# A routed expert layer with a scan branch: the down product in plain float32, the shares applied to its result, W1 and W3 split ahead of the blocks

## The chip, the cores and the metric

The kernel runs on one core of a Trainium2 chip. The metric is the device time of one execution in microseconds (us); lower is better. The core has five instruction streams that run side by side and wait for each other through semaphores: PE (TensorE, matrix products), DVE (VectorE), ACT (ScalarE), POOL (GpSimd) and SP (which here only issues transfers).

## The reference, cut to what matters

`x` is 8 x 256 tokens of width 128. The layer normalises it and adds two branches to it, a scan along the 256 positions of each sequence and a mixture of 8 experts of which each token takes two.

```python
xn = _layernorm(x, axis=-1)
x = x + _L0_attn_ref(xn, Wf, Wi, Wh) + _L0_ffn_ref(xn, gate_w, w1, w3, w2)

def _L0_ffn_ref(x, gate_w, w1, w3, w2):
    logits = jnp.einsum('btd,de->bte', x, gate_w)
    probs = jax.nn.softmax(logits, axis=-1)
    expert_weights, expert_indices = jax.lax.top_k(probs, TOP_K)      # TOP_K = 2
    expert_weights = expert_weights / expert_weights.sum(-1, keepdims=True)
    out = jnp.zeros_like(x)
    for i in range(E):                                                # E = 8, F = 512
        wi = jnp.where(expert_indices == i, expert_weights, 0.0).sum(-1)
        h = jax.nn.silu(jnp.einsum('btd,df->btf', x, w1[i])) * jnp.einsum('btd,df->btf', x, w3[i])
        out = out + jnp.einsum('btf,fd->btd', h, w2[i]) * wi[..., None]
    return out
```

The share `wi` multiplies the result of the down product with `w2`. Since it is one number for each token, it may as well multiply `h` ahead of that product.

## The kernel before

**Head.** The tokens are loaded, normalised (`xn`), turned (`xnT`) and multiplied with the gate. A chain on DVE picks two experts for each token, counts tokens by expert and gives each token slot a place. 32 small products (L915) invert that list: `index` then says which token row stands in which slot of the NB = 39 blocks of 128 slots, each block with one expert. `xn` is written to device memory with each token's two shares as columns 128 and 129. POOL gathers a block's rows from there into `xg` (L393), ten blocks ahead.

**Blocks.** For block c, PE turns the gathered rows (`turn_x`, L939); ACT and DVE split the turned rows into a rounded part `xg_hi` and a rest `xg_lo`. The products with W1 and W3 (`up`, L931 to L933) each take three passes over 512 columns in the format float32r: high x high, high x low, low x high. ACT takes silu of the gate, DVE multiplies silu, share and up product into `hb` (L747). PE turns `hb` in four pieces (`turn_h`, L966); ACT rounds the turned piece into `hT_hi` (L526), DVE takes the rest into `hT_lo` (L755). The product with W2 (`down`, L980 and L982) goes over four pieces, each with two instructions: `hT_hi` against the high and low parts of W2 side by side (256 columns), and `hT_lo` against the high part (128 columns). DVE adds the two halves (L762) into `yb`, and POOL scatters `yb` to device memory (L399).

PE's order is written by hand: block c's turn has `turn_h(c-2)`, `down(c-3)`, on some turns the two transposes of a scan sequence (L990), `turn_x(c+1)`, then `up(c)`. The scan's steps stand beside the blocks on ACT and DVE, from block `FIRST = 5` on.

**Weights.** Each of W1, W3 and W2 comes in four pieces of two experts (512 KB, 1024 columns). A piece is loaded into `raw`, which is the low half of `split`; a high part is rounded from it (ACT at L431 for the first nine pieces, DVE at L698 for the last three), and POOL leaves the rest in place (L381, 12 pieces). POOL does five pieces ahead of the first gathers and seven behind the tenth gather. Since blocks stand in the order of their experts, PE waits at every fourth block for the experts that it needs by then; the numbers it waits for are read from `expert_no1` into registers at L1009, seven loads, ahead of the first block.

**Tail.** After the last scatter all slot results are read back from `y_rows` in eight loads, added to the base by DVE (L846) and stored.

Of the kernel before, what the change touches and what calls it, by code (L numbers as in the profile page):

```python
# [25 lines left out]
P = 128  # L26
# [5 lines left out]
LOOP = 4  # L32
# [19 lines left out]
def mixed_layer(nc, x, Wf, Wi, Wh, gate_w, w1, w3, w2, out):  # L52
# [21 lines left out]
    with ExitStack() as ctx:  # L74
# [60 lines left out]
        expert_no1 = sb("expert_no1", [1, NB], I32)  # L135
# [15 lines left out]
        hT_hi = sb("hT_hi", [P, 2, F], F32R)  # L151
        hT_lo = sb("hT_lo", [P, 2, F], F32R)
# [8 lines left out]
        xgT_ps, y_ps, h_ps = bank[5][:, 0:P], bank[6][:, 0:2 * P], bank[7][:, 0:S]  # L161

        hT_of = [hT_ps] * (NB - 1) + [gate_ps[NB % 2]]
        y_of = [y_ps] * (NB - 1) + [up_ps[NB % 2][:, 0:2 * P]]
# [19 lines left out]
        raw_in = [[sem(f"raw_in{m}_{g}") for g in range(E // 2)] for m in range(3)]  # L184
# [37 lines left out]
        hi_by_dve = sem("hi_by_dve")  # L222
        w1_lo_ready = sem("w1_lo_ready")
        up_split = sem("up_split")
        down_split = sem("down_split")
# [21 lines left out]
        hT_hi_ready = sem("hT_hi_ready")  # L247
        hT_lo_ready = sem("hT_lo_ready")
# [25 lines left out]
        FIRST = 5  # L274
# [11 lines left out]
        SPLIT_ORDER = (W1, W3, W2)  # L286
# [12 lines left out]
        def _(sp):  # L299

            def weights_in(m, g):

                experts = slice(2 * g, 2 * g + 2)
                dst = raw[:, piece(m, g)]
                if m == W2:
                    sp.dma_start(dst.rearrange("p (e c d) -> p e c d", e=2, c=FC),
                                 w2[experts].rearrange("e (c p) d -> p e c d", p=P)).then_inc(raw_in[m][g], 16)
                else:
                    sp.dma_start(dst.rearrange("p (e f) -> p e f", e=2),
                                 (w1, w3)[m][experts].rearrange("e p f -> p e f")).then_inc(raw_in[m][g], 16)  # L310
# [17 lines left out]
            for m in SPLIT_ORDER:  # L328
                weights_in(m, 3)
# [12 lines left out]
        def _(pool):  # L342
# [30 lines left out]
            def low_part(m, g):  # L373
                if g < 3:
                    pool.wait_ge(hi_by_act, 3 * g + SPLIT_ORDER.index(m) + 1)
                else:
# [673 lines left out]
```

## Time and profile before

| | |
|---|---|
| three timed runs | 177.26, 177.28 and 178.39 us, median 177.28 us |
| the profiled execution | 177.13 us, of which the span of the instructions is 175.3 us |
| PE, DVE, POOL, ACT busy | 144.5, 133.8, 107.5, 98.0 us |
| mean granted clock of PE | 0.919 of full |

The time of an execution has 1.8 us around the span that no engine's row covers. Busy shares are means over stages: about 40 us of head, some 119 us of blocks, and 16 us of tail.

### The profile page before, as it was taken

The page shows a single profiled execution, that of the slowest core. Times are in us where ns is not written, and L with a number is a line of the kernel's source. Part 1 is how long each engine was busy: PE and PEld are TensorE (multiplying, and loading weights), DVE is VectorE, ACT ScalarE, POOL GpSimd, SP SyncE. Part 2 cuts the span into 40 slices and gives each one's busy share as a digit, 9 for nine tenths or more (in the row PEclk, how much of TensorE's full clock was granted, in tenths as well). Part 3 has the DMA queues.
Part 4 walks back from the last instruction along what each step waited for, and adds up shares of the span by engine and source line. Part 5 has one row for each costly group of instructions (what it writes and reads, how often), then busy time and mean ns, then how long its engine had stood idle before and what let it go on. Part 6 is the DMA issues. An engine that isn't in the chain of part 4 may idle for free.

```text
span 175.3 us, 3547 instructions
## 1 busy us (share of the span) xinstructions
PE 144.5 (82%) x956; PEld 125.0 (71%) x956; DVE 133.8 (76%) x336; ACT 98.0 (56%) x188; POOL 107.5 (61%) x113
## 2 busy tenths in 40 slices
PE   2968999348994999999999999999999999983000
PEld 2747789326783878888888889898989898972000
DVE  1983689703679798998999989999899899972083
ACT  6089499922552647666676576666765767440000
POOL 5019960477999987777777777777777533335000
PEclk9999579855999999999999999999999999999655
DMA  5999679112100011211111111111233100001596
GB/s 147 315 337 347 173 235 346 39 46 60 31 4 0 4 30 44 66 46 57 53 45 60 49 51 58 49 53 53 45 56 56 45 34 15 30 17 49 183 337 198
DMA packets 14946, 16.93 MB, mean 97 GB/s; under 512 B 2289, under 2 KB 10481, under 8 KB 14801
## 3 DMA queue, kind: packets, MB, share of 16 engines
q1 hardware_dynamic: 11856, 10.51, 19.4%
q0 software_dynamic: 2496, 5.16, 10.8%
q10 hardware_dynamic: 576, 1.05, 1.6%
q8 instruction: 9, 0.15, 0.3%
q14 instruction: 9, 0.07, 0.1%
HBM read 12.04 MB, written 4.67 MB: 95 GB/s over the span
## 4 chain that ended last, share of the span: by engine, by line
PE 75%; DVE 7%; DMA 7%; issue 6%; SPq 1%; ACT 1%; POOL 1%; POOLq 0%; DVEq 0%
PE bank L980 13%; PE bank L931 11%; PE bank L933 10%; PE bank L932 10%; PE bank L966 9%; PE bank L856 6%; PE bank L982 5%; DMA split<-y_rows 3%; PE bank L939 3%; DMA xs<-in_L_attn_x_t_dram 3%; PE bank L868 3%; DVE xn L846 2%; PE bank L915 2%; PE bank L874 1%; DMA y_rows<-yb,index 1%
## 5 line engine op out<-in xcount | busy, mean ns | idle before, releaser
L399 POOL DMA_INDIRECT y_rows<-yb,index x39 | 38.8, 995 | 23.5 <-DVE yb L762 15.3
L393 POOL DMA_INDIRECT xg<-xn_rows,index x39 | 37.8, 969 | 19.2 <-issue 10.7
L980 PE MATMUL bank<-split,hT_hi 128*128 x156 | 41.0, 341 | 0.6 <-DVE yb L762 0.6
L526 ACT ACTIVATE hT_hi<-bank 128x512 fp32r<-128x512 f32 x39 | 23.3, 598 | 22.7 <-PE bank L966 22.7
L931 PE MATMUL bank<-split,xg_hi 128*128 x78 | 35.1, 450 | 0.0
L982 PE MATMUL bank<-split,hT_lo 128*128 x156 | 34.9, 224 | 0.0
L747 DVE SCALAR_TENSOR_TENSOR hb<-silu,slot_share,bank 128x512 f32<-128x512 f32 x39 | 29.0, 743 | 6.8 <-PE bank L933 5.0
L932 PE MATMUL bank<-split,xg_hi 128*128 x78 | 31.5, 403 | 0.0
L933 PE MATMUL bank<-split,xg_lo 128*128 x78 | 31.4, 403 | 0.0
L520 ACT ACTIVATE silu<-bank 128x512 f32<-128x512 f32 x39 | 23.3, 596 | 14.2 <-PE bank L933 14.0
L755 DVE TENSOR_TENSOR hT_lo<-bank,hT_hi 128x512 fp32r<-128x512 f32 x39 | 26.9, 690 | 5.1 <-ACT hT_hi L526 3.9
L980 PEld LDWEIGHTS bank<-split,hT_hi 128*128 128x128 f32 x156 | 29.5, 189 | 0.9 <-issue 0.8
L982 PEld LDWEIGHTS bank<-split,hT_lo 128*128 128x128 f32 x156 | 30.0, 192 | 0.0
L381 POOL TENSOR_TENSOR split<-split 128x1024 fp32r<-128x1024 f32 x12 | 28.2, 2374 | 1.9 <-DVE xn L585 1.2
L966 PE MATMUL bank<-ident,hb 128*128 128x128 f32 x156 | 23.5, 273 | 2.6 <-DVE hT_lo L755 2.6
L966 PEld LDWEIGHTS bank<-ident,hb 128*128 128x128 f32 x156 | 19.1, 140 | 8.5 <-issue 3.7
L856 PE MATMUL bank<-ident,ones 128*128 128x256 bf16 x115 | 18.4, 333 | 8.0 <-issue 4.9
L856 PEld LDWEIGHTS bank<-ident,ones 128*128 128x128 bf16 x115 | 13.5, 120 | 11.5 <-issue 8.1
L933 PEld LDWEIGHTS bank<-split,xg_lo 128*128 128x128 f32 x78 | 15.1, 194 | 3.8
L514 ACT ACTIVATE xg_hi<-bank 128x128 fp32r<-128x128 f32 x39 | 10.5, 270 | 13.0 <-PE bank L939 13.0
L931 PEld LDWEIGHTS bank<-split,xg_hi 128*128 128x128 f32 x78 | 15.8, 202 | 2.2 <-issue 0.2
L762 DVE TENSOR_REDUCE yb<-bank 128x128 f32<-128x256 f32 x39 | 16.2, 415 | 0.9 <-PE bank L982 0.9
(116 smaller groups left out, 187.5 us busy)
## 6 DMA issues: line engine op xcount, KB each, us to landing
split<-in_L_ffn_w_dram SPq DMA_DIRECT2D x12, 512.0 KB, 7.0
xn_rows<-xn SPq DMA_DIRECT2D x1, 1040.0 KB, 5.2
xs<-in_L_attn_x_t_dram SPq DMA_DIRECT2D x4, 256.0 KB, 3.7
split<-y_rows SPq DMA_DIRECT2D x4, 256.0 KB, 5.8
split<-y_rows ACTq DMA_DIRECT2D x4, 256.0 KB, 6.2
out_dram<-xn SPq DMA_DIRECT2D x4, 256.0 KB, 2.6
xg<-xn_rows,index POOLq DMA_INDIRECT x39, 2.6
y_rows<-yb,index POOLq DMA_INDIRECT x39, 2.3
```

Source lines behind the costliest of these rows:

```text
L381: done = nc.gpsimd.tensor_tensor(split[:, LO, piece(m, g)], raw[:, piece(m, g)], split[:, HI, piece(m, g)].bitcast(F32), ALU.subtract)
L393: nc.gpsimd.indirect_dma_start(xg[:, j, :], None, xn_rows, bass.IndirectOffsetOnAxis(ap=index[:, b, 0:1], axis=0)).then_inc(gathered[j], 16)
L399: nc.gpsimd.indirect_dma_start(y_rows, bass.IndirectOffsetOnAxis(ap=index[:, b, 1:2], axis=0), yb[:, b % AHEAD, :], None).then_inc(scatter ...
L747: nc.vector.scalar_tensor_tensor(out=hb[:, c % 2, :], in0=silu[:, c % 2, :], scalar=slot_share[:, c % AHEAD:c % AHEAD + 1], in1=up_ps[c % ...
L755: nc.vector.tensor_tensor(hT_lo[:, c % 2, :], hT_of[c][:, :], hT_hi[:, c % 2, :].bitcast(F32), ALU.subtract).then_inc(hT_lo_ready, 1)
L856: nc.tensor.matmul(bank[idle_bank][:, 2 * P:], ones[:, :], ident[:, :].bitcast(BF16), start=True, stop=True)
L931: nc.tensor.matmul(out_ps, xg_hi[:, j, :], weights(HI, at, F), start=True, stop=False)
L932: nc.tensor.matmul(out_ps, xg_hi[:, j, :], weights(LO, at, F), start=False, stop=False)
L933: return nc.tensor.matmul(out_ps, xg_lo[:, j, :], weights(HI, at, F), start=False, stop=True)
L966: last = nc.tensor.transpose(hT_of[c][:, f * P:(f + 1) * P], hb[:, c % 2, f * P:(f + 1) * P], ident[:, :])
L980: nc.tensor.matmul(y_of[c].rearrange("p (n d) -> p n d", n=2), hT_hi[:, j, rows], split[:, :, bass.ds(w_at, D)], start=(f == 0), stop=False)
L982: last = nc.tensor.matmul(y_of[c][:, P:2 * P], hT_lo[:, j, rows], weights(HI, w_at, D), start=False, stop=(f == FC - 1))
```

## The change

- The down product takes `hT` and W2 as plain float32, one product of 128 x 128 x 128 for each piece, where it took two float32r instructions over high and low parts. `hT` is one copy by ACT; `hT_low` on DVE is gone.
- The share multiplies the result: `yb` is `y` times the share, where DVE added two halves. `hb` is silu times the up product. All shares are now worked out by fours, at c % 4 == 1.
- W2 stays as loaded, in `w2_sb`. Only W1 and W3 are split, eight pieces: ACT makes all eight high parts, seven of them one after the other ahead of the shares' sigmoid; POOL makes five low parts, DVE three, right behind the first column of `index`.
- `up(0)` waits for all eight low parts, and `down(0)` for all of W2. The waits at every fourth block are gone, and with them `expert_no1` and its seven register loads. W2's last three pieces are loaded behind the store of `xn`.
- The scan's steps start beside block 3 instead of 5.

```diff
-        split = sb("split", [P, 2, 3 * E * F], F32R)
+        split = sb("split", [P, 2, 2 * E * F], F32R)
+        w2_sb = sb("w2_sb", [P, E * F])
...
-        FIRST = 5
+        FIRST = 3
...
-        SPLIT_ORDER = (W1, W3, W2)
+        PIECES = [(m, g) for g in range(E // 2) for m in (W1, W3)]
+
+        LO_BY_POOL = 5
...
+            for m, g in PIECES[2:]:
+                weights_in(m, g)
             weights_in(W2, 0)
-            for g in (1, 2):
-                for m in SPLIT_ORDER:
-                    weights_in(m, g)
...
             sp.dma_start(xn_rows.rearrange("(p t) d -> p t d", p=P), xn[:, :, :]).then_inc(xn_stored, 16)
-            for m in SPLIT_ORDER:
-                weights_in(m, 3)
+            for g in (1, 2, 3):
+                weights_in(W2, g)
...
+            def low_part(n):
+                pool.wait_ge(hi_by_act, n + 1)
+                nc.gpsimd.tensor_tensor(split[:, LO, piece(*PIECES[n])], raw[:, piece(*PIECES[n])],
+                                        split[:, HI, piece(*PIECES[n])].bitcast(F32), ALU.subtract
+                                        ).then_inc(lo_by_pool, 1)
...
-            for m in SPLIT_ORDER:
-                low_part(m, 0)
-            low_part(W1, 1)
-            low_part(W3, 1)
+            for n in range(LO_BY_POOL):
+                low_part(n)
             pool.wait_ge(index_ready, 1)
             pool.wait_ge(xn_stored, 16)
             for b in range(EARLY):
                 gather(b)
-            low_part(W2, 1)
-            for g in (2, 3):
-                for m in SPLIT_ORDER:
-                    low_part(m, g)
...
-            high_part(W3, 0)
-            high_part(W2, 0)
-            high_part(W1, 1)
-            high_part(W3, 1)
+            for n in range(1, len(PIECES)):
+                high_part(n)
             nc.scalar.preload_act_table_set("sigmoid_and_others")
...
-            high_part(W2, 1)
-            for m in SPLIT_ORDER:
-                high_part(m, 2)
...
-                nc.scalar.activation(hT_hi[:, c % 2, :], hT_of[c][:, :], ACT.Copy).then_inc(hT_hi_ready, 1)
+                nc.scalar.activation(hT[:, c % 2, :], hT_of[c][:, :], ACT.Copy).then_inc(hT_ready, 1)
...
             nc.vector.tensor_scalar(index[:, :, 0], any1, -1.0, 0.0, ALU.add, ALU.max).then_inc(index_ready, 1)
+            for n in range(LO_BY_POOL, len(PIECES)):
+                low_part(n)
...
-                need(dve, slot_share_ready, c)
-                nc.vector.scalar_tensor_tensor(out=hb[:, c % 2, :], in0=silu[:, c % 2, :],
-                                               scalar=slot_share[:, c % AHEAD:c % AHEAD + 1], in1=up_ps[c % 2][:, :],
-                                               op0=ALU.mult, op1=ALU.mult).then_inc(hb_ready, 1)
-
-            def hT_low(c):
-                need(dve, hT_hi_ready, c)
-
-                need(dve, y_ps_ready, c - 2)
-                nc.vector.tensor_tensor(hT_lo[:, c % 2, :], hT_of[c][:, :], hT_hi[:, c % 2, :].bitcast(F32), ALU.subtract
-                                        ).then_inc(hT_lo_ready, 1)
+                nc.vector.tensor_tensor(hb[:, c % 2, :], silu[:, c % 2, :], up_ps[c % 2][:, :], ALU.mult
+                                        ).then_inc(hb_ready, 1)
...
-                nc.vector.tensor_reduce(yb[:, c % AHEAD, :], y_of[c].rearrange("p (n d) -> p d n", n=2), AX.X, ALU.add
-                                        ).then_inc(yb_ready, 1)
+                need(dve, slot_share_ready, c)
+                nc.vector.tensor_scalar(yb[:, c % AHEAD, :], y_of[c], slot_share[:, c % AHEAD:c % AHEAD + 1], None,
+                                        ALU.mult).then_inc(yb_ready, 1)
...
-                split_done(up_split, c)
+                if c == 0:
+                    pe.wait_ge(lo_by_pool, LO_BY_POOL)
+                    pe.wait_ge(lo_by_dve, len(PIECES) - LO_BY_POOL)
...
-                    nc.tensor.matmul(y_of[c].rearrange("p (n d) -> p n d", n=2), hT_hi[:, j, rows],
-                                     split[:, :, bass.ds(w_at, D)], start=(f == 0), stop=False)
-                    last = nc.tensor.matmul(y_of[c][:, P:2 * P], hT_lo[:, j, rows], weights(HI, w_at, D),
-                                            start=False, stop=(f == FC - 1))
+                    last = nc.tensor.matmul(y_of[c], hT[:, j, f * P:(f + 1) * P], w2_sb[:, bass.ds(at + f * D, D)],
+                                            start=(f == 0), stop=(f == FC - 1))
...
-            last_expert = {c: pe.value_load(expert_no1[0:1, c + LOOP - 1:c + LOOP], min_val=1, max_val=E)
-                           for c in range(0, ALL_SPLIT, LOOP)}
```

PE inside the run of blocks, from the turning of `hb` to the first `up` instruction of a block, before:

```order
L966 MATMUL bank<-ident,hb 128x128 [waits hT_lo_ready,hb_ready]
L966 MATMUL bank<-ident,hb 128x128 x3
L980 ISA [waits yb_ready,hT_lo_ready]
L980 MATMUL bank<-split,hT_hi 128x256
L982 MATMUL bank<-split,hT_lo 128x128
L980 ISA
L980 MATMUL bank<-split,hT_hi 128x256
L982 MATMUL bank<-split,hT_lo 128x128
```

The same place now:

```order
L916 MATMUL bank<-ident,hb 128x128 [waits hT_ready,hb_ready]
L916 MATMUL bank<-ident,hb 128x128 x3
L929 REGISTER_ALU [waits yb_ready,hT_ready]
L929 MATMUL bank<-w_sb,hT 128x128
L929 ISA
L929 MATMUL bank<-w_sb,hT 128x128
L929 ISA
L929 MATMUL bank<-w_sb,hT 128x128
```

A piece of the down product is one instruction of the program where it was two, and it waits for ACT's copy instead of DVE's rest.

PE between the inverse products of the head and the first block, before (the pair of L1009 rows stands there seven times):

```order
L915 MATMUL bank<-in_block,in_row 128x39 x7
L923 TENSOR_LOAD expert_at [waits expert_ready]
L1009 TENSOR_LOAD expert_no
L1009 ISA x2
...
L860 UNCONDITIONAL_BRANCH
L856 MATMUL bank<-ident,ones 128x256 x8
L860 REGISTER_ALU
L860 COMPARE_AND_BRANCH
L939 MATMUL bank<-ident,xg 128x128 [waits gathered0,index_ready]
```

The same place now:

```order
L872 MATMUL bank<-in_block,in_row 128x39 x7
L880 TENSOR_LOAD expert_at [waits expert_ready]
L817 UNCONDITIONAL_BRANCH
L813 MATMUL bank<-ident,ones 128x256 x8
L817 REGISTER_ALU
L817 COMPARE_AND_BRANCH
L896 MATMUL bank<-ident,xg 128x128 [waits gathered0,index_ready]
L896 MATMUL bank<-ident,xg 128x128 [waits xg_lo_ready,gathered1]
L888 ISA [waits xg_lo_ready,lo_by_dve,lo_by_pool]
```

The seven register loads are gone, and the first `up` waits for the low parts of both engines.

DVE from the first column of `index` to the first rest of gathered rows, before:

```order
L701 TENSOR_SCALAR index<-bank 128x39 [waits inverse_ready]
L702 TENSOR_SCALAR is_first<-bank 128x39
L703 TENSOR_SCALAR second<-bank 128x39
L704 SCALAR_TENSOR_TENSOR empty<-bank,dump_row 128x39
L707 SCALAR_TENSOR_TENSOR dest_a<-bank,second 128x39 [waits index_step]
L698 CAST split<-split 128x1024 [waits raw_in0_3]
L711 TENSOR_TENSOR index<-dest_a,empty 128x39 [waits index_step]
L698 CAST split<-split 128x1024 [waits raw_in1_3]
L698 CAST split<-split 128x1024 [waits raw_in2_3]
L718 SCALAR_TENSOR_TENSOR slot_share<-xg,is_first 128x1 [waits gathered0]
L738 TENSOR_TENSOR xg_lo<-bank,xg_hi 128x128 [waits xg_hi_ready]
```

The same place now:

```order
L681 TENSOR_SCALAR index<-bank 128x39 [waits inverse_ready]
L676 TENSOR_TENSOR split<-split 128x1024 [waits hi_by_act] x3
L684 TENSOR_SCALAR is_first<-bank 128x39
L685 TENSOR_SCALAR second<-bank 128x39
L686 SCALAR_TENSOR_TENSOR empty<-bank,dump_row 128x39
L689 SCALAR_TENSOR_TENSOR dest_a<-bank,second 128x39 [waits index_step]
L692 TENSOR_TENSOR index<-dest_a,empty 128x39 [waits index_step]
L710 TENSOR_TENSOR xg_lo<-bank,xg_hi 128x128 [waits xg_hi_ready] x2
```

Three subtractions of 1024 columns stand where three casts of 1024 columns stood, now ahead of the rest of the index.

## Rows read from the trace of the kernel before

**Rows 1.** The page: busy time of the engines; GB/s in 40 slices of the span.

```profile
PE 144.5 (82%) x956; PEld 125.0 (71%) x956; DVE 133.8 (76%) x336; ACT 98.0 (56%) x188; POOL 107.5 (61%) x113
...
GB/s 147 315 337 347 173 235 346 39 46 60 31 4 0 4 30 44 66 46 57 53 45 60 49 51 58 49 53 53 45 56 56 45 34 15 30 17 49 183 337 198
```

**Rows 2.** Stretches: busy us (count) of PE, PEld, DVE, ACT, POOL; PEclk, DMA share, GB/s.

```profile
40.20:44.20 4.00, 4.00 (x11) 3.05 (x12) 1.50 (x5) 1.15 (x3) 2.91 (x4) 0.50 0.23 54
100.00:150.00 50.00, 50.00 (x341) 44.60 (x340) 45.91 (x108) 33.30 (x75) 33.14 (x34) 1.00 0.18 46
```

**Rows 3.** Timeline of PE in one block: start us, us, engine, line, operation, count.

```profile
102.52 0.60 PE L966 MATMUL bank<-ident,hb 128*128 128x128 f32 x4
102.87 0.37 PE L980 MATMUL bank<-split,hT_hi 128*128 x1
...
103.82 0.29 PE L939 MATMUL bank<-ident,xg 128*128 128x128 f32 x1
...
104.19 0.40 PE L932 MATMUL bank<-split,xg_hi 128*128 x1
...
105.36 0.60 PE L966 MATMUL bank<-ident,hb 128*128 128x128 f32 x4
```

**Rows 4.** Timeline of PE's weight loads there: first and last of a down product's eight.

```profile
102.85 0.19 PEld L980 LDWEIGHTS bank<-split,hT_hi 128*128 128x128 f32 x1
...
103.64 0.19 PEld L982 LDWEIGHTS bank<-split,hT_lo 128*128 128x128 f32 x1
```

**Rows 5.** Line 868, 16 plain float32 products with the gate; then its timeline.

```profile
L868 PE MATMUL bank<-gate_sb,xnT x32: 176/257/377, 13.0 to 18.5; 128*128 128x8 f32 x32
...
13.80 1.93 PE L868 MATMUL bank<-gate_sb,xnT 128*128 128x8 f32 x16
```

**Rows 6.** Timeline of PE from the head to the first block; register loads, line 1009 (PE's queue).

```profile
37.20 1.86 PE L856 MATMUL bank<-ident,ones 128*128 128x256 bf16 x8 [4.92 <-issue]
38.86 0.42 PE L939 MATMUL bank<-ident,xg 128*128 128x128 f32 x1
...
40.29 0.79 PE L931 MATMUL bank<-split,xg_hi 128*128 x1
...
L1009 PEldq TENSOR_LOAD <-expert_no x7: 295/299/312, 32.5 to 36.5; - x7
```

**Rows 7.** Timeline of POOL and DVE there: first gather, index, first landing.

```profile
32.81 1.17 POOL L393 DMA_INDIRECT xg<-xn_rows,index  x1 [7.79 <-DVE index L701]
...
32.31 0.20 DVE L701 TENSOR_SCALAR index<-bank 128x39 int32<-128x39 f32 x1 [0.94 <-PE bank L915]
...
35.52 0.26 DVE L718 SCALAR_TENSOR_TENSOR slot_share<-xg,is_first 128x1 f32<-128x1 f32 x1 [0.45 <-DMA xg<-xn_rows,index]
```

**Rows 8.** Line 846, a DVE operation on two SBUF tiles: min, median, max ns.

```profile
L846 DVE TENSOR_TENSOR xn<-xn,split x8: 685/693/693, 166.5 to 172.0; 128x512 f32<-128x512 f32 x8
```

**Rows 9.** Timelines of PE, DVE and POOL, 47 to 68 us.

```profile
47.24 0.63 PE L966 MATMUL bank<-ident,hb 128*128 128x128 f32 x4
...
55.68 0.63 PE L966 MATMUL bank<-ident,hb 128*128 128x128 f32 x4 [2.58 <-DVE hT_lo L755]
...
67.85 0.60 PE L966 MATMUL bank<-ident,hb 128*128 128x128 f32 x4
...
50.98 1.65 DVE L728 TENSOR_TENSOR first_share<-xg,is_first 128x4 f32<-128x4 f32 x1
...
60.82 1.60 DVE L769 SCALAR_TENSOR_TENSOR f_part<-xnT,gru_cols,f_part 128x256 f32<-128x256 f32 x1
...
50.21 7.02 POOL L381 TENSOR_TENSOR split<-split 128x1024 fp32r<-128x1024 f32 x3 [0.17 <-POOL split L381]
```

**Rows 10.** Timelines of PE and POOL at the last blocks.

```profile
157.10 0.38 PE L980 MATMUL bank<-split,hT_hi 128*128 x1 [0.61 <-DVE yb L762]
...
160.24 0.97 POOL L399 DMA_INDIRECT y_rows<-yb,index  x1 [0.30 <-issue]
```

**Rows 11.** Timeline of ACT: high parts in a row, then the shares.

```profile
14.02 3.88 ACT L431 ACTIVATE split<-split 128x1024 fp32r<-128x1024 f32 x4
...
21.69 0.23 ACT L470 ACTIVATE xn<-gap 128x16 f32<-128x16 f32 x1 [2.48 <-DVE gap L615]
```

More of the change, by code:

```diff
@@ L150, in mixed_layer @@
         hb = sb("hb", [P, 2, F])
-        hT_hi = sb("hT_hi", [P, 2, F], F32R)
-        hT_lo = sb("hT_lo", [P, 2, F], F32R)
+        hT = sb("hT", [P, 2, F])
         slot_share = sb("slot_share", [P, AHEAD])
@@ L183, in mixed_layer @@
         cols_in = sem("cols_in")
-        raw_in = [[sem(f"raw_in{m}_{g}") for g in range(E // 2)] for m in range(3)]
+        raw_in = [[sem(f"raw_in{m}_{g}") for g in range(E // 2)] for m in range(2)]
+        w2_in = sem("w2_in")
         row_up_ready = sem("row_up_ready")
@@ L221, in mixed_layer @@
         hi_by_act = sem("hi_by_act")
[L222 to L225, printed above, removed]
+        lo_by_pool = sem("lo_by_pool")
+        lo_by_dve = sem("lo_by_dve")
         open_ready = sem("open_ready")
@@ L371, in _ @@
             nc.gpsimd.tensor_scalar(twice_wh[:, :], gru_cols[:, 2:3], 2.0, None, ALU.mult).then_inc(wh_ready, 1)
[L373 to L376, printed above, removed]
-                    pool.wait_ge(hi_by_dve, SPLIT_ORDER.index(m) + 1)
-                if m == W3:
-                    pool.wait_ge(w1_lo_ready, g + 1)
-                done = nc.gpsimd.tensor_tensor(split[:, LO, piece(m, g)], raw[:, piece(m, g)],
-                                               split[:, HI, piece(m, g)].bitcast(F32), ALU.subtract)
-                if m == W1:
-                    done.then_inc(w1_lo_ready, 1)
-                else:
-                    done.then_inc(up_split if m == W3 else down_split, 2)
+            def low_part(n):
[3 more added lines that the diff above has]
+                                        ).then_inc(lo_by_pool, 1)
             def gather(b):
@@ L427, in _, with high_part @@
             nc.scalar.preload_act_table(ACT.Sqrt)
-            def high_part(m, g):
+            def high_part(n):
+                m, g = PIECES[n]
                 act.wait_ge(raw_in[m][g], 16)
@@ L456, in _ @@
             std_of(1)
-            high_part(W1, 0)
+            high_part(0)
             act.wait_ge(rstd_step, 5)
@@ L726, in shares_from @@
                     landed(dve, gathered, c + n)
-                need(dve, hb_ready, c + count - 1 - AHEAD)
+                need(dve, yb_ready, c + count - 1 - AHEAD)
                 nc.vector.tensor_tensor(first_share[:, 0:count], xg[:, j:j + count, D], is_first[:, c:c + count],
                                         ALU.mult).then_inc(slot_share_step, 1)
-                dve.wait_ge(slot_share_step, c // LOOP)
+                dve.wait_ge(slot_share_step, c // LOOP + 1)
                 nc.vector.tensor_tensor(slot_share[:, j:j + count], first_share[:, 0:count],
@@ L806, in dve_block @@
                 gated(c)
-                if (c + 1) % LOOP == 0:
-                    shares_from(c + 1)
-                if c > 0:
-                    hT_low(c - 1)
+                if c % LOOP == 1:
+                    shares_from(c - 1)
                 if c > 1:
@@ L824, in dve_block @@
                     scanned(beside(c, 3))
-            share_of(0)
             xg_low(0)
-            share_of(1)
             xg_low(1)
-            share_of(2)
-            share_of(3)
             for c in range(NB):
                 dve_block(c)
-            hT_low(NB - 1)
             result(NB - 2)
@@ L972, in down @@
                 j = c % 2
-                split_done(down_split, c)
-                need(pe, hT_lo_ready, c)
+                if c == 0:
+                    pe.wait_ge(w2_in, 16 * (E // 2))
+                need(pe, hT_ready, c)
                 if c < NB - 1:
```

50 lines of the change are left out of this document (16 added, 34 removed).

## The prediction

> **What bounds the kernel now.** The page first: PE is busiest, DVE not far behind [rows 1]. Since shares over the whole span mix stages, the stretches come next. From 100 to 150 us PE is busy 50.00 of 50 us at full clock: there is no gap for a wait to fill, and the blocks go at PE's pace [rows 2]. One block then runs from one turning of `hb` to the next, 102.52 to 105.36: 2.84 us. The down product takes 0.95 us of it (102.87 to 103.82), the last five of the six `up` instructions 1.17 us (104.19 to 105.36), 0.234 us each [rows 3].
>
> What paces the down product is read from its weight loads: eight of them, from 102.85 to 103.64, seven steps of 0.113 us [rows 4]. Its streams are shorter. At 2.4 GHz, the level that the full clock stands for, 256 columns take 0.107 and 128 columns 0.053 us, together 0.160, while a pair of loads takes 0.226. So this product goes at the pace of loading, with the streams underneath.
>
> Two places outside that run are PE's waits. Ahead of the blocks PE stands 4.92 us with nothing but its own queue to blame, and its queue shows seven register loads at L1009 there, from 32.5 on [rows 6]. And between 47.24 and 67.85 six blocks take 20.61 us where six of 2.84 are 17.04: 3.6 us are lost [rows 9].
>
> **The change part by part.** The sum is made against the profiled execution, 177.1 us, which lies 0.15 us under the median.
>
> *Down product on PE.* It issues four products of 128 x 128 x 128 in plain float32. What one of these costs is shown nowhere, but its kin is: the 16 products with the gate are plain float32, the trace has 32 instructions for them, and 16 of those go by in 1.93 us; with 0.26 for the last, that is (1.93 - 0.26) / 15 = 0.111 us from one to the next [rows 5]. So one product is two loads and two streams, and the four pieces give eight loads, as many as now. The gate's streams have 8 columns, ours 128. Lower end: they too hide under the loads, 0.111 each, 8 x (0.111 - 0.113) = -0.02 us a block, -0.6 over 39. Upper end: each instruction streams its columns twice, 256 / 2.4 = 0.107 us, and pays on top what an `up` instruction pays over its 512 columns, 0.234 - 0.213 = 0.02; 0.127 each, +0.11 a block, +4.4 in all. Load and stream are then so close in length that I take the middle, 0.118: +0.04 a block, **+1.6 us**.
>
> A rule of the Trainium skill speaks against the change here: "FP8 and Floating Point Precision", TensorE Precision Notes, says that a true float32 product takes four passes through the array. By that alone a piece streams 512 columns where it now streams 384, and if streams set the pace the sum would rise by 4 x 128 / 2.4 = 0.21 us a block, 8.3 us in all, to some 179. The rows put loads ahead of streams, so I don't follow it; no run here shows the passes themselves yet.
>
> *The stalls at 47 to 68 us.* DVE's `first_share` has four columns and takes 1.65 us, and `f_part` takes 1.60, both while POOL is in its low parts, 50.21 to 57.23 and on; behind the first, PE waits 2.58 us for `hT_lo` [rows 9]. Both operations read two SBUF tiles. After the change POOL has no low part behind its gathers, so nothing of this collides: **-3.5 us** of the 3.6, with 3.0 as the least (2.58 and part of the second). "SBUF — State Buffer", SBUF: two separate sides, in the Trainium skill, tells of a port pair that DVE and GpSimd lock against each other, for DVE operations with two SBUF inputs against a GpSimd operation that reads SBUF; these rows agree with 1.65 us for four columns.
>
> *The head.* Without the seven loads PE goes on at 32.5 and its eight warm-up products are done before the first gathered rows are there; the landing, some 0.05 us ahead of 35.52, sets `turn_x(0)` [rows 7]. From `turn_x(0)` to `up(0)` it now takes 38.86 to 40.29, 1.43 us [rows 6]; so `up(0)` could start at 37.0, 3.3 us earlier. But DVE has three subtractions of 1024 columns between the index at 32.31 and the first `xg_lo`. A pair of SBUF tiles of 512 columns costs 0.69 [rows 8], so 1024 cost under 1.38; I take 1.2, 3.6 in all, to 36.1, and 0.6 for the five small index operations behind them: `xg_lo(0)` at 36.7, `up(0)` some 0.7 later, 37.4. The gathers may suffer from these subtractions: the first, which ran beside a cast, took 1.17 [rows 7] where a scatter at the end takes 0.97 [rows 10]. With 0.3 for two of them I take 37.7: **-2.6 us**. Bounds: -3.3, and -0.2 if the first gather can't end before the subtractions do (36.1 + 0.97, landing 1.5 later as now from 33.98 to 35.5, the second one 1.3 behind, 0.3 to `up`: 40.1).
>
> *Cover of the moved splitting.* ACT's seven high parts start at 14.02 and take 3.88 / 4 = 0.97 each, to 20.8; with the table's load the shares come at about 22.2 where now at 21.69 [rows 11], and `xn`'s store 0.5 us later. It hides behind POOL's wait of 7.79 us for the index [rows 7]. The last W3 piece is the eighth: it and 1 MB of tokens are 5.2 MB, which the first slices of 4.38 us have moved by about 18 us (147, 315, 337, 347 GB/s make 5.0 MB by 17.5) [rows 1], ahead of ACT's turn at 19.8. POOL does five low parts ahead of the index as before. W2's last pieces take the places in the queue that others had, over 10 us ahead of `down(0)`. All this at nothing. If ACT came over 5 us late, `xn` would be late for the gathers and every microsecond would count.
>
> *The clock.* From 40.2 to 44.2 PE is granted 0.50, the 1.2 GHz level, after its idle time from 32.3 to 37.2 [rows 2, 6]; 4 us at half rate cost 2. After the change PE idles from about 33.5 to 37.5, so I keep this at zero, with -2 if the clock stays up and +1.6 if the slow stretch lasts to 44.3 all the same.
>
> *Tail.* `down(37)` waits 0.61 us for DVE's `yb(36)`, which stood behind an `hT_low`; that goes, and the last scatter at 160.24 goes with it [rows 10]: **-0.6 us** (-0.4 to -1.0). In the run itself DVE sheds `hT_low` and half of the reduction, worth nothing where PE sets the pace.
>
> Sum: 177.1 + 1.6 - 3.5 - 2.6 - 0.6 = **172.0 us**.
>
> **The rivals.** *Load and stream one after the other (slower).* If a plain float32 instruction's weights can't be loaded while the one before streams, each of 312 costs 0.111 + 0.107 = 0.218, +0.105 x 312 = +32.8: with the other terms 203. It decides from 0.134 each on, where the gains of 6.7 us are used up. For it: no row shows a plain float32 stream longer than 8 columns. Against it: loads of the same 128 x 128 float tiles run beside streams of 256 columns now [rows 4], and the gate's pace is that of loads alone. 8%.
>
> *Streams as long as the upper end.* 0.127 each: 174.8. For it, the 0.02 that every `up` instruction pays though its load is hidden [rows 3]. 20%.
>
> *The added columns count in full.* A piece streams 128 columns more than now if each instruction streams its columns twice (4 x 128 against 256 + 128). If the loads hide none of them, 0.053 us for each of 156 pieces is +8.3 in place of the +1.6: 178.7. Against it: now the loads hide all streams, 0.160 under 0.226 [rows 4]. 6%. This is what the page on precision, cited above from the Trainium skill, would make of it; so far the rows on loads speak against it.
>
> *The head gives nothing.* DVE's subtractions hold the gathers back and `up(0)` stays at 40.1: 174.4. For it, the 1.65 us of a four-column operation [rows 9] show how long one of the two can hold the other; against it, the gather that ran beside casts lost only 0.2. 13%.
>
> *The change doesn't relieve DVE's collisions.* Then 172.0 + 3.5 = 175.5; but POOL's low parts are gone from there. 3%.
>
> **How the numbers follow.** My forecast holds 50%: 172.0, with a range of its own from 168 to 174. Two of the three milder rivals together give 177. The range from 167.8 to 175.2 takes in the lower ends of clock (-2), head and loads, and each single rival but the added columns and the slower one. A measurement of this kernel tells about 1% from no change, that is 175.5 to 179.1 as the band. Faster by over 1%: 0.50, 0.19 of the 0.20, 0.12 of the 0.13 and 0.02 of the 0.03, 0.83 in all. Same: the 0.06 of the added columns and what is left of the others, 0.08. Slower: the 0.08 and 0.01 for two rivals at once, 0.09.
>
> **What the profile after would show.** `down` with eight loads 0.11 to 0.12 apart, and 2.8 to 2.95 us from one turning to the next; `up(0)` near 37.7; no PE wait of over 1 us between 40 and 70; the last scatter 5 us earlier. The forecast is wrong if the steps of `down` lie above 0.13, if the first gather takes over 2 us, or if PE waits for a low part.

## The result and the profile after

| | before | after |
|---|---|---|
| timed side by side, median | 177.83 us (four runs, 177.26 to 180.04) | 170.91 us (four runs, 170.25 to 175.75) |
| the profiled execution, its span | 177.13, 175.3 us | 170.58, 168.7 us |
| PE, DVE, POOL, ACT busy | 144.5, 133.8, 107.5, 98.0 us | 143.0, 104.2, 92.2, 96.9 us |

The ratio after to before is 0.961, with a 95% interval from 0.954 to 0.968: the change is faster by 3 to 5%. Some medians in this document contain runs in which PE's clock was low for longer; the ratios leave these out.

The page of the kernel after, its busy line and the groups of the down product (L929). A row of `x312` for 156 products says that each is still two loads and two streams.

```profile
PE 143.0 (85%) x956; PEld 123.9 (73%) x956; DVE 104.2 (62%) x294; ACT 96.9 (57%) x187; POOL 92.2 (55%) x106
...
L929 PE MATMUL bank<-w_sb,hT 128*128 x312 | 41.1, 275 | 0.2 <-DVE yb L726 0.2
L929 PEld LDWEIGHTS bank<-w_sb,hT 128*128 128x128 f32 x312 | 37.8, 192 | 0.4 <-issue 0.4
```

Stretches of the kernel after, with the columns of [rows 2]. From 100 to 150 us PE is as full as before, while DVE fell from 45.91 to 32.49 us and POOL from 33.14 to 24.35. That bought nothing there: PE sets the pace.

```profile
18.00:22.00 4.00, 4.00 (x24) 2.74 (x24) 3.27 (x12) 3.98 (x4) 4.00 (x2) 0.57 0.37 93
22.00:26.00 4.00, 4.00 (x39) 3.59 (x39) 3.60 (x12) 3.99 (x5) 2.69 (x2) 1.00 0.70 220
...
38.00:42.00 4.00, 4.00 (x11) 3.02 (x11) 1.18 (x3) 1.05 (x3) 3.08 (x4) 0.51 0.23 51
...
100.00:150.00 50.00, 50.00 (x341) 44.58 (x340) 32.49 (x87) 31.36 (x69) 24.35 (x25) 1.00 0.15 36
```

The first two of these stretches in the kernel before, where the granted clock (third column from the end) is lower:

```profile
18.00:22.00 4.00, 4.00 (x22) 3.08 (x22) 2.74 (x11) 1.51 (x4) 4.00 (x2) 0.50 0.54 146
22.00:26.00 4.00, 4.00 (x31) 3.24 (x30) 3.23 (x12) 3.98 (x4) 2.85 (x2) 0.77 0.83 250
```

PE's timeline in the kernel after: the head (`turn_x(0)`, `turn_x(1)`, `up(0)`), turnings of `hb` at 42.56 and on, then one block, then the last turning. In brackets, idle time ahead and what ended it.

```profile
31.57 1.78 PE L813 MATMUL bank<-ident,ones 128*128 128x256 bf16 x8 [0.24 <-issue]
35.49 0.45 PE L896 MATMUL bank<-ident,xg 128*128 128x128 f32 x1 [2.13 <-DMA xg<-xn_rows,index]
37.38 0.48 PE L896 MATMUL bank<-ident,xg 128*128 128x128 f32 x1 [1.45 <-DMA xg<-xn_rows,index]
37.58 0.79 PE L888 MATMUL bank<-split,xg_hi 128*128 x1
...
42.56 0.60 PE L916 MATMUL bank<-ident,hb 128*128 128x128 f32 x4
...
44.51 0.60 PE L916 MATMUL bank<-ident,hb 128*128 128x128 f32 x4
...
58.71 0.60 PE L916 MATMUL bank<-ident,hb 128*128 128x128 f32 x4
...
102.17 0.60 PE L916 MATMUL bank<-ident,hb 128*128 128x128 f32 x4
102.61 1.06 PE L929 MATMUL bank<-w_sb,hT 128*128 x8
...
105.02 0.60 PE L916 MATMUL bank<-ident,hb 128*128 128x128 f32 x4
...
149.69 0.60 PE L916 MATMUL bank<-ident,hb 128*128 128x128 f32 x4
```

Three things are read here. The eight `down` instructions take 1.06 us, the last of them 0.275, so (1.06 - 0.275) / 7 = 0.112 us from one to the next, where it was 0.113 [rows 4]; a block takes 102.17 to 105.02, 2.85 us, and took 2.84 [rows 3]. From 44.51 to 58.71 five blocks take 14.20 us, 2.84 each: the stalls of [rows 9] are gone. And PE no longer stands still for its own queue (0.24 us where it was 4.92 [rows 6]); it now waits for the gathers, 2.13 and 1.45 us.

DVE's and POOL's timelines after, at that place and in the first blocks:

```profile
31.37 0.20 DVE L681 TENSOR_SCALAR index<-bank 128x39 int32<-128x39 f32 x1 [1.01 <-PE bank L872]
31.48 3.49 DVE L676 TENSOR_TENSOR split<-split 128x1024 fp32r<-128x1024 f32 x3
...
43.37 0.15 DVE L700 TENSOR_TENSOR first_share<-xg,is_first 128x4 f32<-128x4 f32 x1
...
49.14 0.48 DVE L733 SCALAR_TENSOR_TENSOR f_part<-xnT,gru_cols,f_part 128x256 f32<-128x256 f32 x1
```

```profile
31.86 1.88 POOL L382 DMA_INDIRECT xg<-xn_rows,index  x1 [7.17 <-DVE index L681]
34.05 1.74 POOL L382 DMA_INDIRECT xg<-xn_rows,index  x1 [0.30 <-issue]
36.10 0.94 POOL L382 DMA_INDIRECT xg<-xn_rows,index  x1 [0.30 <-issue]
```

`first_share` fell from 1.65 to 0.15 us and `f_part` from 1.60 to 0.48 [rows 9]. The first gather, beside DVE's subtractions, grew from 1.17 [rows 7] to 1.88; the second took 1.74, and the third, behind them, 0.94.

The first and the last turning of `hb` in the kernel before:

```profile
45.14 0.60 PE L966 MATMUL bank<-ident,hb 128*128 128x128 f32 x4
...
155.87 0.62 PE L966 MATMUL bank<-ident,hb 128*128 128x128 f32 x4
```

In sum, of the 6.6 us between the spans, 2.58 are gained by the first turning of `hb` (45.14 before, 42.56 now), 3.60 from there to the last turning, which ran from 45.14 to 155.87 (110.73 us) and now from 42.56 to 149.69 (107.13), and 0.42 behind it (19.43 and 19.01 us to the end of the span). Not all of the 2.58 comes from the change; the part on the prediction takes it apart.

### The profile page after: what moved, and what is told of

Read it like the earlier page. It is cut to its first block, busy times and chain, and to the rows that moved or that the text cites. A ratio compares the mean times of both kernels' runs of the same rounds, so it can differ in the third digit from the quotient of the medians.

```text
span 168.7 us, 3406 instructions
## 1 busy us (share of the span) xinstructions
PE 143.0 (85%) x956; PEld 123.9 (73%) x956; DVE 104.2 (62%) x294; ACT 96.9 (57%) x187; POOL 92.2 (55%) x106
## 4 chain that ended last, share of the span: by engine, by line
PE 76%; DMA 11%; DVE 7%; POOL 2%; SPq 2%; issue 1%; POOLq 0%; ACT 0%; DVEq 0%
PE bank L929 20%; PE bank L888 11%; PE bank L889 11%; PE bank L890 11%; PE bank L916 10%; DMA split<-y_rows 4%; DMA xs<-in_L_attn_x_t_dram 3%; PE bank L896 3%; PE bank L872 2%; PE bank L825 2%; PE bank L813 2%; DMA xg<-xn_rows,index 2%; PE bank L831 1%; DMA y_rows<-yb,index 1%; POOL xg L382 1%
## 5 line engine op out<-in xcount | busy, mean ns | idle before, releaser
L382 POOL DMA_INDIRECT xg<-xn_rows,index x39 | 39.3, 1007 | 18.8 <-issue 11.3
L929 PE MATMUL bank<-w_sb,hT 128*128 x312 | 41.1, 275 | 0.2 <-DVE yb L726 0.2
L929 PEld LDWEIGHTS bank<-w_sb,hT 128*128 128x128 f32 x312 | 37.8, 192 | 0.4 <-issue 0.4
L718 DVE TENSOR_TENSOR hb<-silu,bank 128x512 f32<-128x512 f32 x39 | 26.8, 687 | 14.7 <-PE bank L890 12.7
L505 ACT ACTIVATE hT<-bank 128x512 f32<-128x512 f32 x39 | 23.3, 597 | 19.6 <-PE bank L916 19.6
L726 DVE TENSOR_SCALAR yb<-bank,slot_share 128x128 f32<-128x128 f32 x39 | 13.7, 350 | 21.2 <-PE bank L929 21.2
L888 PEld LDWEIGHTS bank<-split,xg_hi 128*128 128x128 f32 x78 | 15.3, 196 | 2.1 <-issue 0.2
L889 PEld LDWEIGHTS bank<-split,xg_hi 128*128 128x128 f32 x78 | 15.3, 196 | 1.8
L710 DVE TENSOR_TENSOR xg_lo<-bank,xg_hi 128x128 fp32r<-128x128 f32 x39 | 10.9, 281 | 6.4 <-ACT xg_hi L493 6.3
L896 PE MATMUL bank<-ident,xg 128*128 128x128 f32 x39 | 11.2, 286 | 3.6 <-DMA xg<-xn_rows,index 3.6
L373 POOL TENSOR_TENSOR split<-split 128x1024 fp32r<-128x1024 f32 x5 | 11.6, 2358 | 1.8 <-DVE xn L564 1.8
(111 smaller groups left out, 143.0 us busy)
```

What stands on the lines that cost most here:

```text
L382: nc.gpsimd.indirect_dma_start(xg[:, j, :], None, xn_rows, bass.IndirectOffsetOnAxis(ap=index[:, b, 0:1], axis=0)).then_inc(gathered[j], 16)
L505: nc.scalar.activation(hT[:, c % 2, :], hT_of[c][:, :], ACT.Copy).then_inc(hT_ready, 1)
L718: nc.vector.tensor_tensor(hb[:, c % 2, :], silu[:, c % 2, :], up_ps[c % 2][:, :], ALU.mult).then_inc(hb_ready, 1)
L888: nc.tensor.matmul(out_ps, xg_hi[:, j, :], weights(HI, at, F), start=True, stop=False)
L889: nc.tensor.matmul(out_ps, xg_hi[:, j, :], weights(LO, at, F), start=False, stop=False)
L896: nc.tensor.transpose(xgT_ps, xg[:, c % AHEAD, 0:D], ident[:, :]).then_inc(xgT_ps_ready, 1)
```

## The experiments

Theory after the result: the time comes from PE's register loads (about 1.8 us), from POOL's low parts that met DVE in the first blocks (3.6) and a little from the tail; the plain float32 product by itself is worth nothing. Rivals: that the lighter DVE (no `hT_low`) or the float32 product pays, that DVE has slack for the collisions, or that the product hides a cost which one more column would show.

**1. The register loads back**, in the kernel after, ahead of the first block:

```diff
+            for n in range(7):
+                pe.value_load(expert_at[0:1, n:n + 1], min_val=0, max_val=(E - 1) * F)
```

> The changed kernel with seven register loads put back ahead of the first block (their values are not used). My theory: the loads were part of the path. Seven of 0.66 us hold PE from 31.5 to about 36.1, eight warm-up products follow, the first turn of gathered rows comes at about 37.4 instead of 35.5 and the first up product 1.4 later, at 38.8 to 39 instead of 37.6: +1.3 us, about 172.2. Rival: the gathers' landings at 35.5 and 37.3 cover the loads, and the time stays within 0.4 of the changed kernel's 170.9.

173.43 us median, ratio to before 0.974 (0.969 to 0.980). PE's timeline of this kernel:

```profile
37.88 1.87 PE L813 MATMUL bank<-ident,ones 128*128 128x256 bf16 x8 [4.87 <-issue]
...
40.97 0.79 PE L888 MATMUL bank<-split,xg_hi 128*128 x1
```

The idle time of [rows 6] is back, 4.87 for 4.92 us. Here `index` starts at 33.05, so it is 7.92 us to `up(0)`; in the kernel after it is 37.58 - 31.37 = 6.21, in the kernel before 40.29 - 32.31 = 7.98. The loads cost 1.71 us of the way (7.92 - 6.21), and only that of 4.9 us idle, since the gathers come next. The median is 1.2 us above the 172.2 expected; the profiled run, 174.49 us, has `index` 1.68 us later than the kernel after, which lies ahead of the loads, with PE's clock at 0.72 from 14 to 18 us where it was at 1.00.

**2. POOL busy again in the first blocks**, in the kernel after: seven subtractions of 1024 columns into a spare tile behind the tenth gather.

```diff
+            for n in range(7):
...
+                nc.gpsimd.tensor_tensor(junk[:, :], raw[:, piece(W3, 0)], split[:, HI, piece(W3, 0)].bitcast(F32),
+                                        ALU.subtract).then_inc(junk_step, 1)
```

> The changed kernel with seven subtractions of 1024 columns on POOL behind the tenth gather, into a tile that nobody reads. My theory: the stalls at 47 to 68 us came from POOL's low parts holding DVE operations on two SBUF tiles; with POOL busy again from about 46 to 62, the four-column share operations and f_part take over 1 us each once more, and PE loses 1.5 to 3.5 us: 172.4 to 174.4. Rival: PE lost that time because hT_low stood behind the shares on a full DVE; now that hT_low is gone, DVE's slack absorbs the holds and the time stays within 0.5 of 170.9.

181.55 us median; 179.87, the lowest, in the profiled run, 9.3 above the kernel after. DVE's timeline of this kernel, and PE's wait behind it:

```profile
51.06 2.56 DVE L741 SCALAR_TENSOR_TENSOR i_part<-xnT,gru_cols,i_part 128x256 f32<-128x256 f32 x1
...
58.52 2.32 DVE L711 TENSOR_TENSOR slot_share<-first_share,xg 128x4 f32<-128x4 f32 x1
60.77 0.34 DVE L734 TENSOR_SCALAR yb<-bank,slot_share 128x128 f32<-128x128 f32 x1
```

```profile
61.34 1.13 PE L937 MATMUL bank<-w_sb,hT 128*128 x8 [2.21 <-DVE yb L734]
```

`yb` reads PSUM and takes its usual time; it is late because it stands behind `slot_share`, four columns in 2.32 us (0.17 in the kernel after). PE waits 1.96, 2.21 and 1.40 us at three places, 5.6 in all, each for a tile of DVE (the other two for `xg_lo`, behind `i_part` and behind `value_seq`, 2.50 us), and then its clock falls to half for 6.8 us, which costs 3.4 us more. So DVE's spare time doesn't absorb the collisions, even without `hT_low`. I had the size wrong: 179.87 us is 5.5 above the upper end of what I expected. Since the scan starts beside block 3 here, `f_part`, `i_part` and `value_seq` fall into POOL's 17 us from 49.48 on, where the kernel before had its first `f_part` at 60.82 [rows 9]; that this made the loss larger than the 3.6 us of before is argued, not tested.

**3. Streams of 256 columns** in the down product of the kernel after; the second half of each result is not used.

```diff
-                    last = nc.tensor.matmul(y_of[c], hT[:, j, f * P:(f + 1) * P], w2_sb[:, bass.ds(at + f * D, D)],
+                    last = nc.tensor.matmul(y_of[c], hT[:, j, f * P:(f + 1) * P], w2_sb[:, bass.ds(at + f * D, 2 * D)],
...
```

> The changed kernel with every instruction of the down product streaming 256 columns instead of 128; the second half of the result is left unread. If a plain float32 instruction streams its columns twice, 256 columns are 512 / 2.4 = 0.213 us, plus 0.02 as in up: 0.234 from one to the next instead of 0.112, +0.97 us a block, +38 us: about 208. If it streams them once, 0.107 us stays under the weight load: 0.112 to 0.127 each, 171 to 176. If load and stream went one after the other, 0.111 + 0.213 at twice: above 0.3 each, over 230.

203.46 us in one run, at full clock from 100 to 150 us. Timelines of PE and of its weight loads:

```profile
123.70 1.89 PE L932 MATMUL bank<-w_sb,hT 128*128 x8
```

```profile
123.59 1.60 PEld L932 LDWEIGHTS bank<-w_sb,hT 128*128 128x128 f32 x8
```

Eight instructions in 1.89 us, the last 0.380: 0.216 us each. Twice 256 columns at 2.4 GHz are 512 / 2.4 = 0.213 us. So each plain float32 instruction streams its columns twice, and the loads, which go on beside the streams, no longer set the pace. With 128 columns the same reckoning gives 0.107 us, just under the load's 0.112: by this estimate the product of the change is free by 0.005 us. "FP8 and Floating Point Precision", TensorE Precision Notes, in the Trainium skill, states four passes for a true float32 product; two instructions of two passes each agree with that.

**4. All eight low parts on POOL**, none on DVE, in the kernel after:

```diff
-        LO_BY_POOL = 5
+        LO_BY_POOL = 8
```

> The changed kernel with all eight low parts on POOL, none on DVE. My theory: the first two gathers took 1.88 and 1.74 us because DVE's three subtractions ran beside them, and PE waited for their landings. POOL ends its eight low parts at about 31.7, the first gather starts at 32.0 and takes 0.95 to 1.0, the second lands 1.25 behind it at about 35.8, and the first up product starts at about 36.2 instead of 37.6: -1.4 us, about 169.5. Rival: the gathers are slow for another reason (the first ones of a queue), they take 1.9 and 1.7 again and POOL's later end makes it +0.3, about 171.2.

174.91 us median, ratio 0.986 (0.982 to 0.990): 4 us slower than the kernel after, where theory and rival had 169.5 and 171.2. DVE's and POOL's timelines of this kernel:

```profile
27.44 2.84 DVE L656 TENSOR_TENSOR in_block<-in_block,token_no 128x1248 f16<-128x1248 f16 x1
30.20 4.64 DVE L662 TENSOR_TENSOR in_row<-row_no,slot_row 128x1024 f16<-128x1024 f16 x4
...
36.95 0.20 DVE L681 TENSOR_SCALAR index<-bank 128x39 int32<-128x39 f32 x1 [1.02 <-PE bank L872]
```

```profile
12.78 19.70 POOL L373 TENSOR_TENSOR split<-split 128x1024 fp32r<-128x1024 f32 x8 [1.04 <-DVE xn L564]
37.44 1.18 POOL L382 DMA_INDIRECT xg<-xn_rows,index  x1 [4.96 <-DVE index L681]
```

The first gather took 1.18 us, so it isn't slow by being the first, and from `index` to `up(0)` (41.72) it is only 4.77 us. But POOL's three further parts now meet DVE's own operations on two SBUF tiles ahead of `index`: L653 takes 2.45 us where the kernel after has 0.80, L656 2.84 for 0.81, the four of L662 4.64 for 2.49. `index` comes 5.6 us later. I had looked only at what stands behind it.

**5. The kernel before with short late low parts**: the seven behind the tenth gather do 8 of 1024 columns, so most of those low parts is left as raw values.

```diff
+                cols = piece(m, g)
+                if (m, g) == (W2, 1) or g > 1:
+                    cols = slice(cols.start, cols.start + 8)
...
```

> The kernel before, with seven of POOL's twelve low parts (those behind the tenth gather) cut from 1024 to 8 columns; the rest of these low parts is left unrounded, so their part of the product is left out. Theory: the 3.6 us lost between 47 and 68 us come from POOL's long low parts meeting DVE's operations on two SBUF tiles, so the six blocks take 17.0 us and the time falls by 3.6 to about 174.1, though hT_low and the reduction over two halves stay on DVE. Rival: DVE is too full there with hT_low in each block; then the stalls stay and the time is within 1 us of before, 177 to 178.

174.69 us median, ratio 0.983 (0.973 to 0.993). PE's and DVE's timelines of this kernel:

```profile
48.31 0.63 PE L969 MATMUL bank<-ident,hb 128*128 128x128 f32 x4
...
68.19 0.60 PE L969 MATMUL bank<-ident,hb 128*128 128x128 f32 x4
...
153.38 0.62 PE L969 MATMUL bank<-ident,hb 128*128 128x128 f32 x4
```

```profile
52.05 0.16 DVE L731 TENSOR_TENSOR first_share<-xg,is_first 128x4 f32<-128x4 f32 x1
...
52.45 0.69 DVE L758 TENSOR_TENSOR hT_lo<-bank,hT_hi 128x512 fp32r<-128x512 f32 x1
```

Seven blocks in 19.88 us, 2.84 each, with `hT_lo` still in every block. From its second turning of `hb` to the last it takes 153.38 - 48.31 = 105.07 us, before 155.87 - 47.24 = 108.63: 3.56 us, the whole of the stalls. The waits at every fourth block and the register loads are still in this kernel. `hT_low` was the operation that PE waited for, but not the cause.

**6. The kernel before without those seven low parts and without the register loads**; block 0 waits for the high parts, and the two-part float32r product stays. The low parts left out keep raw values.

```diff
-            low_part(W2, 1)
-            for g in (2, 3):
-                for m in SPLIT_ORDER:
-                    low_part(m, g)
...
-            last_expert = {c: pe.value_load(expert_no1[0:1, c + LOOP - 1:c + LOOP], min_val=1, max_val=E)
-                           for c in range(0, ALL_SPLIT, LOOP)}
```

> The kernel before without the seven late low parts (their part of the product is left out), without the seven register loads and with one wait for the high parts at block 0; the down product keeps its two float32r instructions with high and low parts. Theory: the gain of the change is the stalls (3.6) and the register loads (1.7) and nothing of the float32 product itself, so 177.7 - 5.3 = 172.4, and with the subtractions on DVE absent at the head (gathers at 1.0 to 1.2 in place of 1.8) up to 1 us less: 171 to 172.5. Rival: the lighter DVE in the blocks (no hT_low, half of the reduction) is worth something by itself; then this stays at 173.5 or more.

170.51 us median, ratio 0.964 (0.959 to 0.969), just below what was expected and as fast as the kernel after. POOL's and PE's timelines of this kernel:

```profile
31.85 1.18 POOL L393 DMA_INDIRECT xg<-xn_rows,index  x1 [6.80 <-DVE index L697]
33.33 1.01 POOL L393 DMA_INDIRECT xg<-xn_rows,index  x1 [0.30 <-issue]
```

```profile
36.43 0.79 PE L927 MATMUL bank<-split,xg_hi 128*128 x1
...
41.93 0.64 PE L962 MATMUL bank<-ident,hb 128*128 128x128 f32 x4
```

The old product in the old number of DVE operations, and with the scan from block 5 on, gives the new time. So the float32 product pays by what it makes unnecessary: four of twelve low parts, so that the other eight fit ahead of the blocks. That twelve would not fit there as cheaply is not tested; experiment 4 shows what three more on POOL cost. The head is even shorter here, since no subtraction runs beside the gathers: `index` at 31.36, as in the kernel after, and `up(0)` at 36.43 for 37.58. That 1.15 us is the price of the three low parts on DVE at this place; at the first turning 0.63 of it is left (41.93 for 42.56), since PE's clock stays at 0.50 until 42 us in both.

**7. More warm-up products** in PE's idle time of the head, in the kernel after:

```diff
-WARM_BLOCKS = 8
+WARM_BLOCKS = 16
...
+            stay_warm(8, 6)
```

> The changed kernel with 16 warm-up products in place of 8 ahead of turn_x(0) and 8 more behind it, in PE's idle time before up(0). Theory: the low clock from 31.7 to 41.9 us follows PE's idle time at 26 to 31 and the waits for the gathers; with more work there it ends earlier or doesn't come, and the blocks up to 42 run at full clock: up to 2 us less, 169 to 170.3. Rival: the low clock comes and lasts as before whatever stands there, and the added products put off up(0): 171 to 172.5.

168.59 to 173.58 us. In the profiled run, 173.54 us, PE's clock was at 0.50 from 14 to 26 us, ahead of the edit, so no ratio is given.

**8. One low part of DVE ahead of its wait** for the inverse, in the kernel after:

```diff
+            low_part(LO_BY_POOL)
...
-            for n in range(LO_BY_POOL, len(PIECES)):
+            for n in range(LO_BY_POOL + 1, len(PIECES)):
```

> The changed kernel with the first of DVE's three low parts put ahead of its wait for the inverse, where DVE stood idle for about 1 us, so that two in place of three stand between the index and the rest of its columns. Theory: the time from the index to up(0) is set by these subtractions and by the gathers that run beside them; one fewer brings the first up 0.6 to 1.1 us forward, 170.0 to 170.4. Rival: the subtraction that is put ahead delays the index by as much as it saves: 170.9 within 0.3.

170.89 us median, ratio 0.959 (0.953 to 0.965): not told apart from the kernel after. POOL's timeline of this kernel shows the step all the same, though PE's clock was at 0.50 from 14 to 26 us in the profiled run (175.07 us) and `index` late for that reason:

```profile
36.64 1.89 POOL L382 DMA_INDIRECT xg<-xn_rows,index  x1 [11.50 <-DVE index L682]
38.83 0.94 POOL L382 DMA_INDIRECT xg<-xn_rows,index  x1 [0.30 <-issue]
```

The second gather, now behind the subtractions, takes 0.94 us for 1.74, and from `index` to `up(0)` it is 41.64 - 36.16 = 5.48 us for 6.21. Experiment 9 has the same 5.5 in a run without that stretch.

**9. Both edits of the head together** (the lines of experiments 7 and 8), beside the unaltered kernel after and the warm-up alone, on one chip.

> The changed kernel with both edits of the head: 16 warm-up products and 8 more behind turn_x(0), and one of DVE's low parts ahead of its wait for the inverse. Theory: the warm-up products bring the full clock back earlier (from the index to the first turn_h 10.05 us where the changed kernel takes 11.19) and the moved low part shortens the way from the index to up(0) by 0.7, of which 0.2 was left at the first turn_h: 1.1 to 1.8 us less than the changed kernel, 168.5 to 169.5. Rival: the low clock keeps its 10 us wherever it begins, and the time is that of the changed kernel within 0.4.

> The changed kernel once more, unaltered, beside the other two on the same chip: 170.3 to 170.9.

> The changed kernel with the warm-up products alone, once more, since three of its four runs had a long stretch of low clock from 13.5 us on, ahead of the edit. Theory: the low clock after the head is cut short (3.4 us where the changed kernel has 10.2), 169.0 to 169.5. Rival: that was due to the disturbed start, and the time is 170.3 to 170.9.

Both edits: 169.21 us median, ratio to before 0.954 (0.949 to 0.958), within the 168.5 to 169.5 expected. The kernel after: 170.39 to 174.91 us, ratio 0.970 (0.965 to 0.976), above what was expected of it; 170.39 us in the profiled run. Warm-up alone: 168.02 to 173.3 us, no ratio. DVE's and PE's timelines with both edits:

```profile
32.18 0.18 DVE L682 TENSOR_SCALAR index<-bank 128x39 int32<-128x39 f32 x1
```

```profile
37.70 0.79 PE L889 MATMUL bank<-split,xg_hi 128*128 x1
```

The same places, and the first turning of `hb`, in the kernel after, unaltered:

```profile
32.07 0.20 DVE L681 TENSOR_SCALAR index<-bank 128x39 int32<-128x39 f32 x1 [1.08 <-PE bank L872]
```

```profile
38.34 0.79 PE L888 MATMUL bank<-split,xg_hi 128*128 x1
...
42.56 0.60 PE L916 MATMUL bank<-ident,hb 128*128 128x128 f32 x4
```

The version with both edits beats both kernels in this comparison, by 1.7% against the kernel after. How much of that is the edits stays open: the kernel after itself was measured at 0.961 and at 0.970, and the profiled runs are only 0.6 us apart (169.82 and 170.39). From `index` to `up(0)` it is 5.52 us with both edits and 6.27 in the unaltered kernel. But from `index` to the first turning it is 9.97 us with both edits and 9.94 with the warm-up alone, for 10.49 and 11.19 in the two profiles of the kernel after: in these profiles, what the moved low part gains at `up(0)` is not there any more at the first turning. What the warm-up does to the clock is not settled: in the profiled runs the low stretch lasted 3.4 us with both edits and 6.8 with the warm-up alone, but in the unedited kernel 10.2 us once and 6.8 the other time.

## Why the prediction was right, and where its steps were off

172.0 us was forecast and 170.9 measured; the mechanism held. About 0.8 us of the gain came with PE's clock, which the forecast had put at nothing. By steps of the sum, in the profiled execution:

| step | forecast | measured |
|---|---|---|
| down product | +1.6 | 0.0 |
| stalls at 47 to 68 us | -3.5 | -3.6 |
| head, up to `up(0)` | -2.6 | -2.7, of which -1.8 by the change |
| clock, `up(0)` to the first turning | 0 | +0.1 |
| tail | -0.6 | -0.4 |
| sum | -5.1 | -6.6 |

**Down product: mis-sized.** The sum took 0.118 us an instruction, the middle between loads (0.111) and streams twice as long with 0.02 on top (0.127). It is 0.112. Experiment 3 shows why: the streams do pass twice, but they pay 0.003 and not 0.02 on top, and 0.107 fits under the load. The lower end was the right value, reached with the upper end's streams. That also settles the rule of the Trainium skill weighed ahead ("FP8 and Floating Point Precision", TensorE Precision Notes): its four passes are there, and the 8.3 us that they would have cost are not, because loads hide them (the estimate of experiment 3). Loads and streams in series, the slower rival, is excluded by the same rows, in which the loads of 1.60 us lie under streams of 1.89, and by the 0.112 itself, where it asked for 0.218.

**Stalls: right**, and the cause is shown from both sides: taking the late low parts away removes them (experiment 5), POOL operations put back make them again (experiment 2). The rule of "SBUF — State Buffer", SBUF: two separate sides, cited ahead, agrees: what reads PSUM, `yb` at 0.34 us in experiment 2, was not held.

**Head: right in sum, by two errors that cancel; that they cancel is luck.** I allowed 0.3 us for two gathers held up by the subtractions. They took 1.88 and 1.74 where 1.17 and 1.00 were usual, so the way from `index` to `up(0)` is 6.21 us, not the 5.4 of the forecast (37.7 - 32.31), and the change gives 7.98 - 6.21 = 1.77. The other 0.94 is `index` itself, at 31.37 for 32.31. That isn't the change: PE's work ahead of it met a shorter low clock in this run, granted 0.57 and 1.00 in the two stretches from 18 to 26 us, where the profiled run of the kernel before had 0.50 and 0.77; across the profiles `index` starts at 31.36 with the old product (experiment 6) and at 33.05 with the new one (experiment 1). In the second profile of the kernel after (experiment 9) `index` came at 32.07 and `up(0)` at 38.34, 0.76 later, and the first turning stands at 42.56 all the same, since the low clock ended earlier there: 4.22 us from `up(0)` on, for 4.98. So by the first turning both profiles gain 2.58 us, of which 1.7 to 1.8 by the shorter way from `index` to `up(0)` and 0.8 to 0.9 with the clock, in the one ahead of `index`, in the other mostly behind `up(0)`. Whether the change has a part in these 0.8 us, two profiles don't tell. The rival that the gathers can't end before the subtractions do was half right: they are slowed, not stopped.

**Cover: right.** ACT's shares followed its seven high parts at 22.14 us, where 22.2 was forecast, and neither tokens nor W2 came late:

```profile
14.10 6.72 ACT L415 ACTIVATE split<-split 128x1024 fp32r<-128x1024 f32 x7
...
22.14 0.23 ACT L452 ACTIVATE xn<-gap 128x16 f32<-128x16 f32 x1
```

**Clock and tail.** PE's clock was at 0.51 from 38 to 42 us, as assumed, though not in the second profile (0.62). The tail's 0.4 lies at the lower end of its bounds; it is the one gain of the float32 product and of the lighter DVE that comes with it, for experiment 6 has 19.35 us behind its last turning and the kernel after 19.01.

**The signs** came as named: steps of 0.112 us, a block of 2.85, `up(0)` at 37.58, no wait of PE over 1 us between 40 and 70, the first gather under 2 us. The last scatter, at 153.55, is 6.7 us earlier, where 5 was named. One slip among the chances: two mild rivals at once were put at 177 us and counted as slower, though 177 lies in the band for the same.

## What to carry to other kernels

Ask of a cheaper formulation what preparation it makes unnecessary, and where that preparation stood: here the product cost the same, and the time came from POOL's work that no longer had to be done beside the blocks, and from register loads that went with it. In these runs POOL's subtractions and DVE's operations on two SBUF tiles didn't run side by side at full pace (four columns took 2.32 us for 0.17), nor did gathers and DVE's subtractions (1.88 us for 0.94); before such an operation is moved to another engine, look for what it will meet at its new place, ahead of the critical point as well as behind it. And when a wait is removed, the gain is the distance to the next wait, 1.7 us of 4.9 here.

## What the runs showed of the hardware that I had not expected

- DVE subtractions of two SBUF tiles slow a gather that POOL issues: 1.88 and 1.74 us beside them, 1.18 and 1.01 where casts stand in their place (experiment 6), 0.94 behind them.
- The same collision reaches f16 operations: 0.81 us became 2.84 beside POOL's low parts (experiment 4). What reads PSUM kept its pace beside POOL's subtractions: `yb` 0.34 us in experiment 2, 0.35 in the kernel after.
- A plain float32 instruction of 128 columns and its weight load are almost equally long, 0.107 (estimate, from 0.216 for 256 columns) and 0.112 us; at 256 columns the stream sets the pace.
- Stretches of low clock in the same kernel's head differ from run to run: after the head 10.2 us in one profile of the kernel after and 6.8 in the other. The ratio of that kernel came out as 0.961 and 0.970, so a handful of runs doesn't tell an edit of the head from no edit below 1%.
